# A mixture-of-experts layer: weights held stationary in place of tokens, tiles of one expert in pairs

**Trace summary.** The page is one execution under the profiler, slowest core; times in us unless marked ns, Lnnn a source line. Parts: engine busy times, 40 slices in busy tenths (PEclk is TensorE's granted clock), DMA queues, the critical chain, the costliest instruction groups (busy, mean ns, idle before and its releaser), DMA issues.

```text
span 1862.4 us, 27141 instructions
## 1 busy us (share of the span) xinstructions
PE 1764.0 (95%) x8166; PEld 1323.1 (71%) x8168; DVE 949.2 (51%) x2464; ACT 627.5 (34%) x1349; POOL 1033.7 (56%) x1058
## 2 busy tenths in 40 slices
PE   5798899999989999999999999999999969999995
PEld 2455565666658888888888888888888846666653
DVE  6577556433314444444444555556556535555555
ACT  5621222222214444444444444444444322222220
POOL 0001777777777777771000665555556067777776
PEclk9898999999989999999999999999999979999997
DMA  6714333645478899986555898889898554333333
GB/s 208 248 45 136 135 128 142 216 157 221 151 280 275 290 289 292 287 287 205 172 176 170 257 281 268 272 267 276 265 277 265 180 163 117 113 114 103 103 105 105
DMA packets 262594, 374.29 MB, mean 201 GB/s; under 512 B 30916, under 2 KB 227640, under 8 KB 261688
## 3 DMA queue, kind: packets, MB, share of 16 engines
q1 hardware_dynamic: 212392, 227.51, 39.4%
q0 software_dynamic: 49920, 145.03, 23.4%
q10 hardware_dynamic: 144, 0.03, 0.0%
HBM read 189.47 MB, written 182.98 MB: 200 GB/s over the span
## 4 chain that ended last, share of the span: by engine, by line
PE 89%; DVE 6%; DMA 1%; issue 1%; ACT 1%; POOL 1%; SPq 1%; POOLq 0%; DVEq 0%; ACTq 0%
PE ps L1260 27%; PE ps L1178 19%; PE ps L1277 13%; PE ps L1195 11%; PE ps L1251 7%; PE ps L1270 3%; PE ps L1160 2%; PE ps L1131 2%; PE ps L1098 1%; PE ps L1147 1%; PE ps L1170 1%; DMA big<-in_x 1%; POOL xe L529 1%; PE ps L1091 1%; SPq L366 0%
## 5 line engine op out<-in xcount | busy, mean ns | idle before, releaser
L529 POOL DMA_INDIRECT xe<-results,slots x512 | 517.5, 1011 | 490.8 <-DMA results<-arena 232.8
L1260 PE MATMUL ps<-big,arena 128*128 x2304 | 546.4, 380 | 2.2 <-ACT arena L647 2.2
L1260 PEld LDWEIGHTS ps<-big,arena 128*128 128x128 f32 x2304 | 427.9, 190 | 73.5 <-issue 3.0
L1028 DVE SCALAR_TENSOR_TENSOR arena<-arena,ps 128x128 f32<-128x128 f32 x576 | 175.0, 344 | 467.3 <-ACT arena L652 393.6
L518 POOL DMA_INDIRECT sorted_rows<-big,slots x256 | 258.3, 1009 | 84.0 <-issue 77.8
L1277 PE MATMUL ps<-big,arena 128*128 x1152 | 296.2, 380 | 0.0
L518 POOL DMA_INDIRECT sorted_rows<-xe,slots x256 | 246.3, 962 | 78.1 <-issue 78.1
L1178 PE MATMUL ps<-arena,w 128*128 128x512 f32 x640 | 287.7, 592 | 0.0
L620 ACT ACTIVATE arena<-ps 128x512 f32<-128x512 f32 (+1 forms) x128 | 76.3, 596 | 544.4 <-PE ps L1178 500.5
L937 DVE TENSOR_TENSOR arena<-arena,ps 128x512 f32<-128x512 f32 (+1 forms) x128 | 88.0, 688 | 329.3 <-ACT arena L620 328.1
L652 ACT ACTIVATE arena<-ps 128x256 f32<-128x256 f32 x288 | 110.7, 384 | 390.9 <-PE ps L1260 390.9
(11 more groups left out here) (160 smaller groups left out, 1355.6 us busy)
## 6 DMA issues: line engine op xcount, KB each, us to landing
arena<-sorted_rows SPq DMA_DIRECT2D x288, 288.0 KB, 3.9
results<-arena SPq DMA_DIRECT2D x288, 256.0 KB, 3.8
big<-in_x SPq DMA_DIRECT2D x32, 512.0 KB, 4.3
sorted_rows<-big SPq DMA_DIRECT2D x2, 4608.0 KB, 23.8
xe<-results,slots POOLq DMA_INDIRECT x512
out<-xe SPq DMA_DIRECT2D x64, 128.0 KB, 2.5
...
```

The lines of the kernel that those rows point to most:

```text
L529: pool.indirect_dma_start(out=gathered_at[i % RING][:, k, :], out_offset=None, in_=results[half], in_offset=bass.IndirectOffsetOnAxis(ap=s ...
L1028: last = nc.vector.scalar_tensor_tensor(eh[n % 2][:, s, :], eg[n % 2][:, s, :], rows[n % RING][:, s, ds(e + D, 1)], ps[:, 2 + n % 2, (2 * ...
L1260: last = mm(ps[:, 2 + n % 2, s * D:(s + 1) * D], rT[n % 2][:, (2 * s + c) * P:(2 * s + c + 1) * P], big[:, ds(at_w + 2 * c * INNER, 2 * IN ...
```

**Timings so far.**

| | us |
|---|---|
| median of 3 runs (1863.17 to 1865.59) | 1865.17 |
| the profiled execution | 1864.31 |
| its span, first to last instruction | 1862.4 |
| stage 1, router | 0 to about 78 |
| stage 2, nine groups | to 543 |
| stage 3, experts | 551 to 1491 |
| stage 4, late groups | 1498 to 1840 |
| end: last tiles added up and stored | 1840 to 1862.4 |

**Reference program.**

```python
scores = jax.nn.sigmoid(h @ gate_w.T)
tki = top_k(masked, 8)[1]                       # 8 of 32 experts, from the 4 best groups
combine = (one_hot(tki, 32) * tkw[..., None]).sum(1)
g = jax.nn.silu(jnp.einsum('th,eih->tei', h, w_gate))     # INNER = 128 for each expert
u = jnp.einsum('th,eih->tei', h, w_up)
routed = jnp.einsum('tei,ehi->th', g * u * combine[:, :, None], w_down)
out = routed + shared(h)
```

**Patch.**

**Experts.** `e_gu` now holds the weights stationary (128 columns of one expert's gate or up weights) and streams the tokens. For a pair whose two tiles belong to one expert this is four matmuls with 256 moving columns, as many as before. The product comes out transposed, as `e_down` wants it, so `h_transpose` and `ehT_copy` go. A pair with two experts takes eight matmuls with 128 moving columns. Gate halves of both tiles now lie beside each other in PSUM, and so do the up halves.

For this the tiles of an expert are dealt in twos: the slots of an even number of tiles come first, and each expert's odd tile, if it has one, lies behind, from tile 2 * SAME = 256 on. Pairs 0 to 127 of a half have one expert, pairs 128 to 143 (32 in both halves) may have two. `r_bases`, `r_slot_table` and `r_tile_experts` get further operations for it, and the constant padding at the start covers tiles USED = 224 to 287 in place of 256 to 287.

The stationary weights have a fixed address: DVE copies a pair's 512 columns (two times 512 for a pair with two experts) from `big` to `wgu` two pairs ahead (`copy_weights`). The token's weight no longer enters in `e_hidden`, since it lies along the wrong axis there; DVE copies the two columns early to `wcol` (`keep_weights`), and both `e_out` multiply with them. SP may load the next rows into a buffer once `r_transpose` and `keep_weights` have read it, and no longer waits for `e_hidden`. `e_down(n-1)` and `e_out(n-1)` move up by one pair.

**End.** For tiles of half 1 the gather ring has DEEP = 8 buffers in place of 4. The last group's `finish_part` goes: the four last tiles are added up first, without the dense FFN's product, and that is added from PSUM in four operations (`finish_tiles`).

PE in the experts, a pair in the middle, before: four transposes of rows, two of the hidden product, `e_down`, and the first matmul of the next `e_gu`.

The diff, cut to its core:

```diff
+    SAME = HT * K // 2
+    USED = 2 * SAME - E
...
+DEEP = 2 * RING
+gathered_at = [a.rearrange("p (k d) -> p k d", d=D) for a in
+               [xe[:, j * K * D:(j + 1) * K * D] for j in range(RING)]
+               + [big[:, AT_ROWS + j * K * D:AT_ROWS + (j + 1) * K * D] for j in range(DEEP - RING)]]
...
+    return i % RING if i < HT else i % DEEP
...
+    return i // RING if i < HT else (i - HT) // DEEP + (HT // RING if i % DEEP < RING else 0)
...
+wcol = sb("wcol", [P, RING, 2])
...
+wgu = [take(4 * INNER * 2).rearrange("p (s w) -> p s w", s=2) for _ in range(2)]
...
+def one_expert(n):
+    return n % PAIRS < SAME
...
-        sp.dma_start(sorted_rows[half][HT * K * P:NSLOT, :]
+        sp.dma_start(sorted_rows[half][USED * P:NSLOT, :]
                      .rearrange("(t p) w -> p t w", p=P),
-                     pad_row.unsqueeze(1).to_broadcast([P, E, ROW])).then_inc(padded[half], 16)
+                     pad_row.unsqueeze(1).to_broadcast([P, NTILE - USED, ROW])).then_inc(padded[half], 16)
...
-            sp.wait_ge(eh_ready, m + 1)
+            sp.wait_ge(rposed, m + 1)
+            sp.wait_ge(wcol_ready, m + 1)
...
+    sp.wait_ge(wgu_ready, ALL)
...
-                pool.wait_ge(out_stored[i % RING], 16 * (i // RING))
+            if turn(i):
+                pool.wait_ge(out_stored[place(i)], 16 * turn(i))
...
-            eg[n % 2], ps[:, 2 + n % 2, :].rearrange("p (s u i) -> p s u i", s=2, u=2)[:, :, 0, :], ACT.Silu
+            eg[n % 2], ps[:, 2 + n % 2, 0:2 * P].rearrange("p (s i) -> p s i", s=2), ACT.Silu
...
+        act.wait_ge(wcol_ready, n + 1)
...
+        nc.scalar.activation(ey[n % RING][:, 0, :], ps[:, 4 + 2 * (n % 2), 0:D], ACT.Copy,
+                             scale=wcol[:, n % RING, 0:1]).then_inc(ey_act, 1)
...
-        if n >= 2:
-            e_out(n - 2)
-    e_out(ALL - 2)
+        if n >= 1:
+            e_out(n - 1)
...
+        tsc(two_u, nt_u, 1, None, ALU.logical_shift_right)
         do(nc.vector.tensor_copy(ntf, nt_u))
-        do(nc.vector.tensor_tensor_scan(endt, ones_e, ntf, 0.0, ALU.mult, ALU.add))
-        do(tt(base, endt, ntf, ALU.subtract))
+        do(nc.vector.tensor_copy(two, two_u))
         tt(in_part, ntf, full, ALU.subtract)
-        do(tt(full, full, base, ALU.add))
+        do(tsc(two, two, 2.0, None, ALU.mult))
+        tt(odd, ntf, two, ALU.subtract)
+        do(nc.vector.tensor_tensor_scan(endt, ones_e, two, 0.0, ALU.mult, ALU.add))
+        do(nc.vector.tensor_tensor_scan(end_odd, ones_e, odd, 0.0, ALU.mult, ALU.add))
...
+        do(tsc(cut, two, float(P), None, ALU.mult))
+        do(tsc(end_odd, end_odd, first_odd, None, ALU.add))
+        do(tt(apart, end_odd, odd, ALU.subtract))
+        tt(full, full, base, ALU.add)
+        do(tt(apart, apart, endt, ALU.subtract))
+        do(tt(odd, odd, apart, ALU.mult))
+        do(tt(full, full, odd, ALU.add))
...
+        do(tt(past, by_expert, cut.unsqueeze(2).to_broadcast([P, E, HT]), ALU.is_ge))
+        do(tt(past, past, apart.unsqueeze(2).to_broadcast([P, E, HT]), ALU.mult))
+        do(tt(work, work, wt, ALU.add))
...
+        do(tt(te_cmp, tile_f.unsqueeze(2).to_broadcast([P, TE_C, E]),
+              end_odd.unsqueeze(1).to_broadcast([P, TE_C, E]), ALU.is_ge))
+        tsc(te_late, tile_f, first_odd, None, ALU.is_ge)
+        tsc(te_f, te_f, float(E - 1), None, ALU.min)
+        do(nc.vector.tensor_reduce(te_odd, te_cmp, AX_X, ALU.add))
+        do(tsc(te_odd, te_odd, float(E - 1), None, ALU.min))
+        do(tt(te_odd, te_odd, te_f, ALU.subtract))
+        do(tt(te_odd, te_odd, te_late, ALU.mult))
+        do(tt(te_f, te_f, te_odd, ALU.add))
...
-        tt(y[:, 0, :], y[:, 0, :], rest, ALU.add).then_inc(summed, 1)
+        last = tt(y[:, 0, :], y[:, 0, :], rest, ALU.add)
+        if i // GT < GROUPS - 1:
+            last.then_inc(summed, 1)
+        else:
+            do(last)
...
+    def finish_tiles():
+        tiles = range((GROUPS - 1) * GT, NT)
+        for i in tiles:
+            combine(i)
+        dve.wait_ge(down_done, CH * GROUPS)
+        for t, i in enumerate(tiles):
+            tt(gathered_at[place(i)][:, 0, :], gathered_at[place(i)][:, 0, :],
+               ps[:, 6 + t // 2, t % 2 * D:(t % 2 + 1) * D], ALU.add).then_inc(summed, 1)
...
-        finish_part(g)
+        if g < GROUPS - 1:
+            finish_part(g)
+        else:
+            finish_tiles()
...
+    def load_tables(n):
+        dve.load(offsets[n // 2 % 3], te_row[0:1, 2 * n:2 * n + 4])
+        dve.load(experts[n // 2 % 3], te_row[0:1, HALVES * NTILE + 2 * n:HALVES * NTILE + 2 * n + 4])
+    def copy_weights(n):
+        if n >= 2:
+            dve.wait_ge(egu_ready, n - 1)
+        for s in range(1 if one_expert(n) else 2):
+            at_w = dve.snap(offsets[n // 2 % 3][2 * (n % 2) + s], min_val=0, max_val=(E - 1) * WEXP)
+            last = nc.vector.tensor_copy(wgu[n % 2][:, s, :], big[:, ds(at_w, 4 * INNER)])
+        last.then_inc(wgu_ready, 1)
...
             dve.wait_ge(ey_ready, n - 1)
-        nc.vector.tensor_copy(ehT[n % 2], ps[:, 4 + 2 * (n % 2), D:2 * D].rearrange("p (s n) -> p s n", n=P)
-                              ).then_inc(ehT_ready, 1)
+        tt(eh[n % 2], eg[n % 2], ps[:, 2 + n % 2, 2 * P:].rearrange("p (s i) -> p s i", s=2),
+           ALU.mult).then_inc(eh_ready, 1)
...
+        dve.wait_ge(wcol_ready, n + 1)
...
-        nc.vector.tensor_copy(ey[n % RING][:, 1, :], ps[:, 5 + 2 * (n % 2), 0:D]).then_inc(ey_dve, 1)
+        tsc(ey[n % RING][:, 1, :], ps[:, 5 + 2 * (n % 2), 0:D], wcol[:, n % RING, 1:2], None,
+            ALU.mult).then_inc(ey_dve, 1)
+    def keep_weights(n):
+        dve.wait_ge(rows_loaded[n % RING], 16 * (n // RING + 1))
+        if n >= RING:
+            dve.wait_ge(ey_act, n - RING + 1)
+            dve.wait_ge(ey_dve, n - RING + 1)
+        for s in range(2):
+            e = dve.snap(experts[n // 2 % 3][2 * (n % 2) + s], min_val=0, max_val=E - 1)
+            last = nc.vector.tensor_copy(wcol[:, n % RING, s:s + 1], rows[n % RING][:, s, ds(e + D, 1)])
+        last.then_inc(wcol_ready, 1)
...
+    load_tables(0)
+    copy_weights(0)
+    copy_weights(1)
+    keep_weights(0)
     for n in range(ALL):
-        if n % 2 == 0:
-            load_experts(n)
+        if n + 2 < ALL:
+            if n % 2 == 0:
+                load_tables(n + 2)
+            copy_weights(n + 2)
+        if n + 1 < ALL:
+            keep_weights(n + 1)
         e_hidden(n)
         if n >= 1:
-            ehT_copy(n - 1)
-        if n >= 2:
-            e_out(n - 2)
+            e_out(n - 1)
         for i, j in sum_after(n):
             sum_step(i, j)
...
-    for t in range(GT):
-        combine((GROUPS - 1) * GT + t)
...
-                j = 2 * s + c
+                j = 2 * c + s
...
         pe.wait_ge(rT_ready, n + 1)
-        for s in range(2):
-            at_w = pe.snap(regs[n // 2 % 3][2 * (n % 2) + s], min_val=0, max_val=(E - 1) * WEXP)
-            for c in range(DC):
-                last = mm(ps[:, 2 + n % 2, s * D:(s + 1) * D], rT[n % 2][:, (2 * s + c) * P:(2 * s + c + 1) * P],
-                          big[:, ds(at_w + 2 * c * INNER, 2 * INNER)], start=c == 0, stop=c == DC - 1)
+        pe.wait_ge(wgu_ready, n + 1)
+        of_s = [(0, 2)] if one_expert(n) else [(0, 1), (1, 2)]
+        for s, end in of_s:
+            for u in range(2):
+                for c in range(DC):
+                    at_w = (2 * c + u) * INNER
+                    last = mm(ps[:, 2 + n % 2, (2 * u + s) * P:(2 * u + end) * P],
+                              wgu[n % 2][:, s, at_w:at_w + INNER],
+                              rT[n % 2][:, (2 * c + s) * P:(2 * c + end) * P],
+                              start=c == 0, stop=c == DC - 1)
         last.then_inc(egu_ready, 1)
-    def h_transpose(n):
+    def e_down(n):
         if n >= 2:
...
         pe.wait_ge(eh_ready, n + 1)
         for s in range(2):
-            last = tp(ps[:, 4 + 2 * (n % 2), D + s * P:D + (s + 1) * P], eh[n % 2][:, s, :], ident[:, :])
-        last.then_inc(hposed, 1)
...
             at_w = pe.snap(regs[n // 2 % 3][2 * (n % 2) + s], min_val=0, max_val=(E - 1) * WEXP)
-            last = mm(ps[:, 4 + 2 * (n % 2) + s, 0:D], ehT[n % 2][:, s, :], big[:, ds(at_w + 2 * D, D)],
+            last = mm(ps[:, 4 + 2 * (n % 2) + s, 0:D], eh[n % 2][:, s, :], big[:, ds(at_w + 2 * D, D)],
                       start=True, stop=True)
         last.then_inc(ey_ready, 1)
...
-            h_transpose(n - 1)
-        if n >= 2:
-            e_down(n - 2)
-    h_transpose(ALL - 1)
-    e_down(ALL - 2)
+            e_down(n - 1)
```

More of the change, by code:

```diff
@@ L151, in build @@
         ne, ntf, endt, base, nt_f, ones_e, full_f, full, unused_f, unused_i = (scratch(E) for _ in range(10))
+        two_f, two, odd, end_odd, apart, cut, first_odd, te_odd, te_late = (logits[:, k * E:(k + 1) * E] for k in range(9))
+        two_u = two_f.bitcast(U32)
+        first_odd, te_odd, te_late = first_odd[:, 0:1], te_odd[:, 0:TE_C], te_late[:, 0:TE_C]
```

(10 more changed lines are left out.)

50 lines of the change are left out of this document (16 added, 34 removed).

**Predicted.** PE's work was taken to bound the experts before (3.25 us a pair), the chain through ACT after (3.12). 1864.3 - 37 + 1 + 14 - 6.5 - 1 = 1835, with 0.9 added 1836 us; 8-in-10 range 1808 to 1860.

**Outcome.** New time over old: 0.9838, so faster.

| | before | after |
|---|---|---|
| median of 4 runs, us | 1865.00 (1863.17 to 1865.59) | 1833.94 (1832.16 to 1838.23) |
| the profiled execution / its span, us | 1864.31 / 1862.4 | 1838.23 / 1836.6 |

The ratio is 0.9838, 95% interval 0.9819 to 0.9858: 31 us less. 1836 was forecast, with 1808 to 1860. The profiled execution of after is the longest of its four.

What follows compares the result with a forecast made beforehand.

Steps and rivals of the forecast that it cites:

- The ring of the pair: Experts: e_gu load, row transposes, ACT's row copy, next load: 1.84 + 1.23 + 0.05 = 3.12 us a pair, 37 us less.
- The rival of 3.03: Experts: way back through ACT hidden, pair at PE's own work, 63 us less in place of 37, 1810 us; chance 0.12.
- The rival of 3.20: Experts: semaphore costs 0.13 again as in the bare pair, 14 us less in place of 37, 1859 us; chance 0.13.
- Mixed pairs: Experts, 32 pairs with 16 passes of 128 columns: twice the weight loads, 1 us more in all, from 0 to 2.
- DVE and POOL: Experts: DVE idle falls from 1.3 to about 0.7 us a pair, a POOL tile takes 12.0 of 13.0 us; cost 0.
- The rival in which the copies starve POOL: Experts: copies throw POOL's instructions back, 16.1 us a tile, 3.86 a pair, 92 us more, 1928 us; chance 0.06.
- Routing: Groups 1 and 4: extra DVE operations delay PE's hidden tile, 11.4 us for both halves plus clock loss; 14 us more, 10 to 19.
- The late product: Routing: the first hidden tile behind the slot table comes 5.7 us later, twice; PE's idle time becomes some 7.4 us.
- the clock in group 1: Routing: PE runs at 1.2 GHz after the idle gap; 2 us added for group 1.
- The end: Last sums: eight buffers remove DVE's 7.24 us wait for the last fetch, 1853.3 in place of 1860.2; 6.5 us less.
- PE idle of 0.1 us a pair: Experts, sign of a right forecast: PE idle some 0.1 us ahead of each e_gu, ended by ACT's copy of the rows.
- PE busy for all of the experts: Experts, sign of a wrong forecast: PE never idle, so a pair takes 3.03 us.

Runs made afterwards that it cites:

- the new order in the experts: Changed kernel with r_transpose(n+1) moved ahead of e_gu(n) on PE and rT_copy(n+1) ahead of e_gate(n) on ACT: 1811.24 us, ratio to before 0.9707.

**Why the prediction was right, point by point.**

| term, us | forecast | shown by the profile of after |
|---|---|---|
| experts, mixed pairs included | -37 + 1 | -33.4 |
| routing | +14 | +15.4 |
| end | -6.5 | -6.6 |
| last pair | -1 | -1.7 |
| stage 1; late groups | 0 | -1.0; +1.5 |
| sum | -29 | -25.8 (the medians: -31.1) |

The profile of after is that of its longest execution. The kernels with the extra copies on DVE and without the scale, whose edits cost or gave nothing, left profiles with spans of 1832.6 and 1832.4, 30 us under that of before; the forecast's -29 fits these better.

**The ring of the pair** was the step on which all hung, and its three pieces came out as they were read: 1.84, 1.23, 0.05 forecast, 1.83, 1.24, 0.05 measured. The rows that gave them were a place where the chain lay bare and one where a load waits for ACT itself. The rival of 3.03 fell because its condition (the next load taken early enough) needs an order that the changed kernel doesn't have, and the experiment that gives it that order did reach 3.03. The rival of 3.20 fell: the semaphore took 0.05 and not 0.13. That the register operation makes the difference is argued from these rows; no run changes it alone.

That the profile has -33.4 and not -36 is partly an accident of this execution. The second `e_gu` of after ran at 1.2 GHz, 3.78 us for its eight passes, where before had 1.99; in the kernel with the extra copies on DVE, which has the same 3.118 us a pair, it took 1.99, and first to last `e_gu` were 898.8 us, 35.2 less than before. 1.8 us of difference between two executions of like work thus lie in one matmul group behind an idle stretch. By the pairs alone it is 256 x 0.129 + 31 x 0.072 = 35.3.

**Mixed pairs** cost 0.057 us more than the others, 1.8 us in 31 of them, in the range of 0 to 2. Twice the weight loads did not pace them: 16 loads fit into 1.79 us, as the row of 16 passes of 64 columns had said.

**DVE and POOL** stayed off the path. DVE's idle time in a pair with sums is (25.9 + 109.3 + 0.9 + 0.6 for `e_hidden`) / 122 = 1.12 us, where 0.7 was forecast: the copies of one column took 0.145 and not 0.18, and neighbouring records overlap, so sums of durations come out too high. A POOL tile takes 8 x (247.0 + 65.2) / 238 = 10.5 us of the 13.0 that it has, where up to 12.0 was forecast. The rival in which the copies starve POOL is refuted, not just unlikely: with half as many copied columns again nothing moved. The rule of the Trainium skill (SBUF — State Buffer, "Who interferes with whom"), that the second engine is blocked fully until the first ends, does not describe what is seen here: a fetch on POOL grew from 981 to 1038 ns, with a copy of 443 ns and two of 145 in every pair, and a fetch with a whole copy inside it took 951 and the copy its usual 0.43 us. The 2.08 us from which the prediction took its bound stood beside a wide DVE operation that was not such a copy.

**Routing.** The late product was placed exactly. Against stage 1's start in the same execution (the second hidden tile at 107.14 in place of 108.18) the first hidden tile of group 1 comes 1.9 us later and the one behind the slot table (174.88 in place of 170.24) 5.7: the 1.9 of small operations and the 3.8 of wide ones. PE's idle time is 7.43, forecast some 7.4. The term that came out larger is the clock in group 1: 2 us forecast, from eight passes that took 3.41 in place of 1.89. In this profile it took 4.2 from the late product to the next group: the slow time reached into the eight passes behind, 8.31 us in place of 5.26, and the next slow stretch, in 206 to 223, cost another 1.2. Group 4 cost 5.9 us, forecast 6.7.

But the 4.2 is that of one execution. The five other profiles with this routing (both kernels with one more copy on ACT, the new order in the experts, the extra copies on DVE, no scale) have 1.4 to 2.9 us there, so the forecast's 2 was a fair size. With the extra copies on DVE, for one, PE had stood idle nearly as long, and only the first eight passes were slow:

```profile
177.11 3.52 PE L1282 MATMUL ps<-shd,arena 128*128 128x256 f32 x8 [7.27 <-DVE arena L992]
180.46 3.60 PE L1265 MATMUL ps<-arena,w 128*128 128x512 f32 x8
```

From stage 1 to the first `e_gu`, the three of the five that have after's order in the experts lost 12.9 to 13.2 us against before, in place of the 15.4. Nor does the idle time alone say how slow the passes behind it are: before, 1.69 us of it left them at 1.99 us, 1.73 us at 3.41. What decides it is open.

**The end** was right to 0.1 us, and the run of that edit alone says that it is this edit. Some of that closeness is luck: the prediction's own figures, 1853.3 in place of 1860.2, are 6.9 apart and not 6.5. Counted from the last hidden tile, DVE did end 7.0 earlier, and the time from there to the end of the span grew from 2.2 to 2.7 us.

**What failed** is a sign, not a term. PE idle of 0.1 us a pair was to show the forecast right, and PE busy for all of the experts to show it wrong, with 3.03. PE reads as busy for all of the experts, and the pair is 3.12. Where matmul records overlap, the busy column can't tell a short wait in each pair; the idle time of the weight loads and the distance of their starts can. The late groups' +1.5 had no term; a third of it is the idle time from the last `e_down` to the first late transpose (7.4 in place of 6.9), and the rest lies in the first late group. With the extra copies on DVE and without the scale there is less than 0.1, so it belongs to this execution and not to the change.

The net of the change is thus three things of different worth: the experts could have given 63 us and gave 35, since the removed work was the cover of ACT's chain; the routing took 13 to 15 back, of which most hung on the order; the end gave 6.6.
